# Layers 1 to 3 of a four-layer kernel: the work between layers reordered by halves of the batch, and the last down product in three terms

## What was changed

In layers 0 to 2 it changes the order of the calls: the Hadamard matmuls and their copies come later, `out_rows` of the second half comes before the first half's `qkv_rows`, `residuals(1, 0)` comes after `wkv(1)`, the last expert's `down` and the dense product are done half by half, and layer 3's turns and qkv products follow tile by tile. Layer 3's queries and keys are turned two tiles at a time at four places inside the gate and up loop. The last down product becomes three terms: GpSimd splits the matrix, ScalarE and VectorE split the hidden activations tile by tile into a ring of two buffers.

```diff
--- before.py
+++ after.py
@@ -305,6 +305,7 @@
         DIAGONAL3 = [n for n, (g, h, k) in enumerate(UNITS3) if k == 2 * h]
         GROUPS3 = [[u for u, v in enumerate(UNITS3) if v[0:2] == (m // 2, m % 2)] for m in range(16)]
         LAG3 = 2
+        TURNS3 = {6: (0, 1), 8: (2, 3), 10: (4, 5), 12: (6, 7)}
 
         def blocks_of(u):
 
@@ -321,6 +322,8 @@
         kz = [s_tok[:, :, :].rearrange("p a d -> p (a d)").rearrange("p (c t) -> p c t", c=DC),
               part(arenaB, 5632, DC * T, r="p (c t) -> p c t", c=DC)]
         hid3 = part(arenaB, 8192, NF * T, r="p (f t) -> p f t", f=NF)
+        w_down3_hi = part(arenaC, 2048, NF * D, r="p (f d) -> p f d", f=NF)
+        hid3_hi = [part(arenaD, 5120 + 1024 * q, 1024, r="p (f n) -> p f n", f=NF) for q in range(2)]
         sq3 = part(arenaD, 0, 1024, r="p (q n) -> p q n", q=2)
         step3 = part(small, 820, 256)
         rms = sb("rms", [P, NT, 32])
@@ -405,8 +408,8 @@
 
         SPLIT = [True, True, True, True]
 
-        QKV_BANK = [None, None, (0, 2), (4, 0, 2)]
-        QKV_TURNED = [None, None, (0, 1), (0, 1, 3)]
+        QKV_BANK = [None, None, (0, 2), (4, 0, 6)]
+        QKV_TURNED = [None, None, (0, 1), (0, 1, 1)]
         TURNED_BANK = [(0, 1, 2, 3), (2, 3, 6, 7), (2, 3, 4, 5), (0, 1, 2, 3)]
         S_BANK = [None, (0, 1, 6, 7), (0, 1, 2, 3), (4, 5, 6, 7)]
         XLO = [xlo, xlo, xlo, xlo3]
@@ -764,6 +767,11 @@
                 for t in range(NT):
                     v = qk3[:, t, :].rearrange("p (g e) -> p g e", e=G3)
                     pool.tensor_tensor(v, v, rmsr[:, t, :].unsqueeze(2).to_broadcast([P, 32, G3]), ALU.mult).then_inc(qk_done, 1)
+
+                v, hi = (m.rearrange("p f d -> p (f d)") for m in (w_down3, w_down3_hi))
+                pool.tensor_tensor(r(hi), v, ones[:, 0:1].to_broadcast([P, NF * D]), ALU.mult).then_inc(had_done, 1)
+                pool.wait_ge(had_done, 7)
+                pool.tensor_tensor(r(v), v, rounded(hi), ALU.subtract).then_inc(had_done, 1)
 
                 for u in DIAGONAL3:
                     pool.wait_ge(exp3_done, 2 * u + 2)
@@ -1010,9 +1018,9 @@
                 shared_hidden(1, f)
             shared_rows(1)
 
-            def token_major(lhs, w, first_bank, ready):
-
-                for t in range(NT):
+            def token_major(lhs, w, first_bank, ready, tiles=range(NT)):
+
+                for t in tiles:
                     for c in range(DC):
                         mm = pe.matmul(bank[first_bank + t // 2][:, (t % 2) * D:(t % 2 + 1) * D], lhs[:, c, t * P:(t + 1) * P],
                                        w[:, c, :], start=(c == 0), stop=(c == DC - 1))
@@ -1058,32 +1066,36 @@
                                        w_rwkv[:, 3, c, :], start=(c == 0), stop=(c == DC - 1))
                     mm.then_inc(s_ready, 1)
 
-                turn_xn(1, range(ST))
-                if layers > 2:
+                def hadamard():
 
                     pe.wait_ge(wff3_in, 16)
+                    pe.wait_ge(kr_done, 2)
                     for i in range(4):
                         if i >= 2:
                             pe.wait_ge(had_copied, i - 1)
                         pe.matmul(bank[i % 2][:, :], con[:, C_HAD:C_HAD + P], w_down3[:, 2 * i:2 * i + 2, :].rearrange("p f d -> p (f d)"),
                                   start=True, stop=True).then_inc(had_ready, 1)
-                    pe.wait_ge(had_copied, 4)
+
+                turn_xn(1, range(ST))
                 pe.wait_ge(fold_split, 7)
                 turned(1, 1)
                 rwkv_product(0, 0, (0, 1))
                 rwkv_product(2, 0, (4, 5))
                 rwkv_product(1, 0, (2, 3))
                 turn_xn(1, range(ST, NT))
+                if layers > 2:
+                    hadamard()
+                    pe.wait_ge(had_copied, 4)
                 turned(1, 3)
                 pe.wait_ge(kr_done, 2)
                 rwkv_product(0, 1, (0, 1))
                 pe.wait_ge(kr_done, 4)
                 rwkv_product(2, 1, (4, 5))
+                rwkv_product(1, 1, (6, 7))
                 pe.wait_ge(v1_done, 1)
                 pe.wait_ge(fold_split, 9)
                 for t in range(ST):
                     lin_rows(t, 2 + t // 2)
-                rwkv_product(1, 1, (6, 7))
                 pe.wait_ge(kr_done, 6)
                 pe.wait_ge(rwkv_done, 1)
                 for t in range(ST):
@@ -1091,13 +1103,13 @@
                 pe.wait_ge(kr_done, 8)
                 for t in range(ST, NT):
                     lin_rows(t, 2 + t // 2)
+                pe.wait_ge(rwkv_done, 2)
+                for t in range(ST, NT):
+                    out_rows(t)
                 if layers > 2:
                     turn_xn(2, range(ST))
                     pe.wait_ge(wq_split, 1)
                     qkv_rows(w_qkv2, w_qkv2_hi, 2, range(ST))
-                pe.wait_ge(rwkv_done, 2)
-                for t in range(ST, NT):
-                    out_rows(t)
             if layers > 2:
 
                 turn_xn(2, range(ST, NT))
@@ -1115,10 +1127,10 @@
                                              [m[:, c, b * S:(b + 1) * S] for m in (xnT, xlo)], c == 0, c == DC - 1)
                             mm.then_inc(rdy, 1)
 
-                def down(e, q):
+                def down(e, q, tiles=range(NT)):
                     pe.wait_ge(gu_split, GU0 + 4 * e + 4)
                     pe.wait_ge(down_split, e + 1)
-                    for t in range(NT):
+                    for t in tiles:
                         if t % 2 == 0:
                             pe.wait_ge(e2_done, 8 * e + t + 2)
                         for f in range(DC):
@@ -1141,14 +1153,21 @@
                         mm = pe.transpose(bank[t // 2][:, (t % 2) * 256 + c * P:(t % 2) * 256 + (c + 1) * P],
                                           ctx_tok[:, t, c * P:(c + 1) * P], ident)
                     mm.then_inc(ctxT_ready, 1)
-                down(E2 - 1, 1)
-                pe.wait_ge(ctxT_done, 4)
-                token_major(ctxT, w_dense, 0, s_ready)
+                for b in range(B):
+                    tiles = range(ST * b, ST * b + ST)
+                    down(E2 - 1, 1, tiles)
+                    if b == 0:
+                        pe.wait_ge(ctxT_done, 4)
+                    token_major(ctxT, w_dense, 0, s_ready, tiles)
             if layers > 3:
 
-                turn_xn(3)
+                turn_xn(3, range(ST))
                 pe.wait_ge(wq_split, 2)
-                qkv_rows(w_qkv3, w_qkv3_hi, 3)
+                qkv_rows(w_qkv3, w_qkv3_hi, 3, range(2))
+                pe.wait_ge(e2_done, E20 + 8 * E2)
+                qkv_rows(w_qkv3, w_qkv3_hi, 3, range(2, 3))
+                turn_xn(3, range(ST, NT))
+                qkv_rows(w_qkv3, w_qkv3_hi, 3, range(3, NT))
                 pe.wait_ge(qkv_done, 4 * NT)
 
                 def turn_qk(t):
@@ -1172,10 +1191,9 @@
                             mm = product(pe, bank[2 * i + n % 2][:, :], [m[:, c, f * P:(f + 1) * P] for m in w],
                                          [m[:, c, b * S:(b + 1) * S] for m in (xnT, xlo3)], c == 0, c == DC - 1)
                         mm.then_inc(rdy, 1)
-                    if n >= 6 and n % 2 == 0 and (n - 6) // 2 < 5:
-                        turn_qk((n - 6) // 2)
-                for t in range(5, NT):
-                    turn_qk(t)
+                    if n in TURNS3:
+                        for t in TURNS3[n]:
+                            turn_qk(t)
                 pe.wait_ge(qT_done, NT)
                 pe.wait_ge(kz_done, 2 * NT)
                 pe.wait_ge(silu3_done, 2 * NF)
@@ -1227,11 +1245,13 @@
                         scores3(u)
                     if u >= LAG3:
                         values3(u - LAG3)
-                pe.wait_ge(had_done, 6)
+                pe.wait_ge(had_done, 8)
                 for t in range(NT):
+                    pe.wait_ge(gu_split, GU0 + 4 * E2 + t + 1)
                     for f in range(NF):
-                        mm = pe.matmul(bank[t // 2][:, (t % 2) * D:(t % 2 + 1) * D], hid3[:, f, t * P:(t + 1) * P], w_down3[:, f, :],
-                                       start=(f == 0), stop=(f == NF - 1))
+                        mm = product(pe, bank[t // 2][:, (t % 2) * D:(t % 2 + 1) * D],
+                                     [hid3_hi[t % 2][:, f, :], hid3[:, f, t * P:(t + 1) * P]],
+                                     [w_down3_hi[:, f, :], w_down3[:, f, :]], f == 0, f == NF - 1)
                     mm.then_inc(g3_ready, 1)
                 pe.wait_ge(wgo3_in, 32)
                 pe.wait_ge(norm3_done, 16)
@@ -1592,11 +1612,13 @@
 
             golden_parts = [golden_zone, lambda: golden_pick(0), lambda: golden_pick(1), golden_weights]
 
-            def residuals(layer, b):
+            def residuals(layer, b, between=None):
 
                 dve.wait_ge(s_done, NT // 2)
                 residual(layer, 2 * b)
                 statistics(layer + 1, 2 * b)
+                if between:
+                    between()
```

(97 more changed lines are left out.)

## What the kernel has to compute

```python
n = layernorm(x)
x = x + mixer(n) * silu(ffn(n))
```

```python
layer 0: mixer = attention, 16 heads of 128     ffn = 8 experts of width 1024, top 2, and a shared one
layer 1: mixer = RWKV time mix                  ffn = one scaled linear layer
layer 2: mixer = small attention with rotary    ffn = 8 gated experts of width 256, dense
layer 3: mixer = differential causal attention, 8 heads, two maps of width 16 each:
                 (attn(q1,k1) v - lambda attn(q2,k2) v) wo.T * 0.2,  q, k RMS-normed
         hidden = fwht(silu(n W1.T) * (n W3.T)) / sqrt(1024)     (1024 wide)
         ffn    = hidden W2.T
```

## Baseline

| | |
|---|---|
| median of three executions | 940.62 us (939.65 to 942.65) |
| the profiled execution, own time | 942.85 us |
| its span | 941.1 us |
| TensorE matmul busy | 884.3 us (94%) |
| VectorE busy | 588.9 us (63%) |
| ScalarE busy | 441.5 us (47%) |
| GpSimd busy | 444.2 us (47%) |
| share of TensorE in the chain of waits | 86% |
| mean granted clock of TensorE | 0.976 |

### Its profile

The page is one execution under the profiler, slowest core; times in us unless marked ns, Lnnn a source line. Parts: engine busy times, 40 slices in busy tenths (PEclk is TensorE's granted clock), DMA queues, the critical chain, the costliest instruction groups (busy, mean ns, idle before and its releaser), DMA issues.

```text
span 941.1 us, 15587 instructions
## 1 busy us (share of the span) xinstructions
PE 884.3 (94%) x5496; PEld 739.0 (79%) x5496; DVE 588.9 (63%) x1210; ACT 441.5 (47%) x890; POOL 444.2 (47%) x299
## 2 busy tenths in 40 slices
PE   5999999999999999999999886899999979989998
PEld 4888888888688899999979675678788957856677
DVE  6799898988850264465485744576676674336632
ACT  3666666666621354555343452533343344246610
POOL 5567676766408266466570110059634245026610
PEclk9999999999999999999999988899999989979999
DMA  8101101010043365454031220011120100000001
GB/s 306 34 18 33 33 17 33 17 33 17 0 168 144 114 209 192 153 182 133 29 87 48 105 86 0 1 45 46 33 56 22 56 1 1 1 1 2 3 1 45
DMA packets 22143, 59.02 MB, mean 63 GB/s; under 512 B 2897, under 2 KB 13393, under 8 KB 19025
## 3 DMA queue, kind: packets, MB, share of 16 engines
q1 hardware_dynamic: 20560, 54.20, 17.3%
q0 software_dynamic: 1536, 4.20, 1.4%
HBM read 50.00 MB, written 8.39 MB: 62 GB/s over the span
## 4 chain that ended last, share of the span: by engine, by line
PE 86%; DVE 8%; ACT 3%; issue 2%; POOL 1%; DMA 1%; POOLq 0%; SPq 0%; DVEq 0%; ACTq 0%
PE banks L101 22%; PE banks L102 21%; PE banks L103 21%; PE banks L903 6%; PE banks L1205 3%; PE banks L1233 3%; PE banks L1192 2%; DVE stats L1269 1%; PE banks L1017 1%; DVE banks L1689 1%; DVE x L1264 1%; DVE xn L1280 1%; PE banks L855 1%; DVE arenaC_rounded L1698 1%; PE banks L856 1%
## 5 line engine op out<-in xcount | busy, mean ns | idle before, releaser
L1854 ACT ACTIVATE banks<-banks,small 128x512 f32<-128x512 f32 x128 | 84.9, 663 | 79.7 <-DVE small L1329 79.7
L1329 DVE TENSOR_REDUCE small<-banks 128x1 f32<-128x512 f32 x128 | 86.8, 678 | 10.5 <-PE banks L103 10.5
L101 PE MATMUL banks<-xnT_rounded,arenaD_rounded 128*128 128x512 f32 x224 | 90.2, 403 | 2.9 <-POOL arenaC_rounded L659 1.5
L102 PE MATMUL banks<-s_tok_rounded,arenaD_rounded 128*128 128x512 f32 x224 | 90.6, 404 | 0.0
L103 PE MATMUL banks<-arenaC_rounded,arenaD_rounded 128*128 128x512 f32 (+1 forms) x256 | 89.5, 350 | 0.0
L103 PE MATMUL banks<-xnT_rounded,arenaC_rounded 128*128 128x512 f32 x192 | 77.4, 403 | 0.0
L103 PE MATMUL banks<-xnT_rounded,arenaD_rounded 128*128 128x512 f32 x192 | 75.9, 395 | 0.0
L101 PE MATMUL banks<-arenaC_rounded 128*128 128x512 f32 (+1 forms) x192 | 71.2, 371 | 1.6 <-DVE arenaC_rounded L1458 1.6
L1344 DVE SCALAR_TENSOR_TENSOR arenaC<-banks,small,arenaC 128x512 f32<-128x512 f32 x96 | 71.1, 741 | 0.0
L102 PE MATMUL banks<-arenaD_rounded,arenaC_rounded 128*128 128x512 f32 (+1 forms) x192 | 68.6, 357 | 0.0
L903 PE MATMUL banks<-arenaC,arenaB 128*128 128x256 f32 x256 | 56.6, 381 | 1.5 <-DVE arenaB L1352 0.8
(11 more groups left out here) (389 smaller groups left out, 2577.8 us busy)
## 6 DMA issues: line engine op xcount, KB each, us to landing
arenaD<-in_wexp SPq DMA_DIRECT2D x8, 1060.0 KB, 6.1
arenaD<-in_wexp SPq DMA_DIRECT2D x8, 1024.0 KB, 5.0
arenaC<-in_wqkv SPq DMA_DIRECT2D x16, 384.0 KB, 3.1
arenaD<-in_wexp SPq DMA_DIRECT2D x8, 512.0 KB, 3.6
slots<-arenaB SPq DMA_DIRECT2D x1, 2560.0 KB, 10.0
arenaB<-in_sw SPq DMA_DIRECT2D x1, 2084.0 KB, 7.5
arenaC<-in_wo SPq DMA_DIRECT2D x1, 2048.0 KB, 14.5
arenaC<-slots SPq DMA_DIRECT2D x8, 256.0 KB, 2.8
```

Of the source, the lines that this page charges most:

```text
L101: pe.matmul(o, r(lhs[0]), r(rhs[0]), start=start, stop=False)
L102: pe.matmul(o, r(lhs[0]), r(rhs[1]), start=False, stop=False)
L1329: dve.tensor_reduce(negmax[:, n % 4:n % 4 + 1], bank[3 + n % 4][:, :], AX.X, ALU.max, negate=True).then_inc(max_done, 1)
L1854: act.activation(prob[r], prob[r], ACT.Exp, bias=negmax[:, r:r + 1], accum_out=rowsum[:, r:r + 1]).then_inc(exp_done, 1)
```

## Timing with the edit

Run time went down by 3.6%.

| | before | after |
|---|---|---|
| median | 941.56 us (939.65 to 942.65, four executions) | 907.88 us (905.87 to 909.4, four executions) |
| ratio, with its 95% interval | | 0.9643 (0.9616 to 0.967) |
| the profiled execution, own time | 942.85 us | 905.87 us |
| its span | 941.1 us | 904.1 us |
| TensorE matmul busy | 884.3 us (94%) | 868.0 us (96%) |

The change takes 33.7 us off the median; the two profiled executions are 37.0 us apart, as the changed kernel's profiled execution is the fastest of its four (mean clock 0.996, the others 0.989 to 0.992). Where those 37.0 us lie is read by cutting both spans at the same events of TensorE's program.

What follows compares the result with a forecast made beforehand. TensorE bounds the kernel except at the joints between layers, where it waits for VectorE and restarts at half clock. 940.6 - 21 (joints) - 4.8 (down product) + 1 (early roundings) = 916 us, range 905 to 927.

Steps and rivals of the forecast that it cites:

- the joints: Waits of TensorE into layer 1, around layer 2, at layer 3, before its scores: 26.5 us idle, 12.5 us clock; 21 us back.
- partly bare: One VectorE chain per joint stays partly uncovered: residuals(1,0) starts after wkv(1), turn_xn(3) waits for residuals(2,1); no separate size.
- the discount by half: At the waits between layers, only a little over half of the 39 us of idle time and clock was taken as regained: 21 us.
- its last stretch: Wait before layer 3's scores: 2.7 us of idle time, 2 us expected back; no clock loss counted there.
- the two early roundings: Two roundings for the last down product fall into layer 3's scores and cost them about 1 us.
- The down product: Last down product: 192 matmuls of 256 columns at 0.12 us take 23.0 us instead of 27.8, 4.8 us less.
- The ring: Last down product's two buffers hold: rounding about 1.02 us and subtraction 1.3 us fit under 2.9 us of matmuls per tile.
- The split of the matrix: GpSimd splits the last down matrix in an estimated 9 us, within its wait before the first mask.
- the ring would run in series: Counter-case in the last down product: 6 tiles x 2.3 us, 14 us more.
- The way to a slower kernel: VectorE's in-order queue only shifts the waits, half their gain is lost, buffers run serially: about 944 us; slower given 0.02.

## Afterwards

### Why the prediction came out as it did

The main cause of the 33.7 us (941.56 to 907.88) is the new order of layers 1 and 2: the stretch from the turns that open layer 1 to those behind the last but one expert of layer 2 took 197.4 us instead of 216.0, and with the old order of these two layers alone put back it took 217.6 us again and the kernel 925.4 us. TensorE waited less for VectorE's residual and layer norm (12.1 us less in that stretch), and the products behind the waits no longer ran at 1.2 GHz (some 6 us less).

- **What bounds the kernel.** It said that TensorE bounds it except at the joints, and that it restarts there at half the clock. Right. TensorE's idle time from 520 us to layer 3's first scores went from 30.0 to 11.0 us, and the granted clock in the stretches around the four joints, 0.84, 0.86, 0.74 and 0.94 before, was 1.00 in all of them.
- **How much of the joints comes back.** It priced the joints at 26.5 us of idle time and 12.5 us of clock, 39 us, and took a little over half of both, 21 us, with 13 in layers 1 and 2 and 8 from there to the scores. This is the term that was mis-sized. By the traces 18.6 and 8.7 us came back, 27.3 us. Of these, 19.0 us were idle time, where the forecast share was 14.3 us: in these stages the waits that the reordering left were at most 1.7 us each, so that the chain said to stay "partly bare" was nearly covered. The other 8.3 us are the clock, where the forecast share was 6.7 us. Two errors nearly cancelled in it. The 12.5 us were too high, as they counted a low clock over the whole stretches, also where TensorE had nothing to do; over its busy time the loss was 8.2 us. And the discount by half was wrong, as the clock stayed at 1.00 behind every wait that was left. That the clock is a cost of its own was shown by the old order with nothing but throw-away matmuls added in the waits: the first two waits ended as late as before, and the kernel took 932.6 us instead of 943.6, 11.1 us less by the ratio.
- **The clock in the scores.** It counted none: its last stretch ended at 835 us, and the clock stood at 0.50 from there to 843 us. This is the part that it missed outright. With the added matmuls the scores and values took 64.7 us instead of 68.4, so the clock is worth 3.7 us there; the changed kernel got it in one profiled execution (65.4 us) and only partly in another (67.3 us). The step "the two early roundings cost the scores about 1 us" was right in kind: they cost 0.7 us at full clock, seen when the old down product was put back (64.7 us).
- **The down product.** It forecast 192 matmuls of 0.12 us, 23.0 us for 27.8. Measured 23.23 us. The ring held with room: 1.05 us of rounding and 1.23 us of subtraction under 2.9 us of matmuls a tile, with ScalarE waiting for TensorE. The split of the matrix took 3.6 + 4.6 us on GpSimd where 9 us had been estimated, and GpSimd still idled 26 us before its first mask. The fear that the ring would run in series, 14 us more, did not come true.
- **The way to a slower kernel.** The fear was that mixed_values(1) and wkv(1), put ahead of residuals(1,0) in VectorE's order, would only shift the wait. They did not: layer 2's first products started 8.0 us sooner after the turns of layer 1 than before (40.4 us, it was 48.4), and the second half's followed 11.05 us behind instead of 20.35, because their chain now runs under the first half's products. The time given for this way was off by itself: 916 us with half of the 21 us lost and 14 us more for the ring is 940 us, not 944.

The measured 907.9 us lies in the range of 905 to 927, 8 us under the 916 predicted. In the two profiled executions, layer 0 left out, the kernel became 35.0 us shorter where 24.8 were forecast. Of the 10 us between, 4.7 are waits and 1.6 clock at the joints, and 4.0 lie in the scores (3.7 of clock that was not counted, and roundings 0.3 us cheaper than the 1 us charged); the down product gave 0.2 us less. So about half of the miss is the clock, most of it in the scores, and nearly as much is idle time.

The page "TensorE: Matmul & The Clock Gate" of the Trainium skill warns, in its section "Seeing it yourself", that the trace's clock events have been observed to be unreliable. In this case durations and clock agree: around the joint into layer 1 a 512-column matmul in the chain of waits, the first behind the wait apart, took 0.43 us while the clock stood at 0.50 and 0.23 us from where it rose.

What stays open: how much the turns of queries and keys two tiles at a time bring. In a single profiled execution with the old places the kernel was 4.0 us longer (908.1 against 904.1), but the ratios, 0.9646 with the old places and 0.9643 and 0.9613 in two measurements of the changed kernel, allow anything between nothing and 3 us. The fall of the clock in the scores also happened in two of the five profiled executions that had the new places of these turns, which eats part of this gain. Open is also how the gain in layers 1 and 2 divides between the Hadamard matmuls, the earlier `out_rows` and the later residuals(1,0), as they were only put back together; by the chain of waits the half of it, 9.3 of 18.6 us, lies between the two halves of layer 2's first products.

### What to carry to other kernels

Where the engine with the most work waits at the joints between layers, split the last products of a layer by halves, so that one half's residual and norm run under the other half's matmuls, and give VectorE and ScalarE the order that frees TensorE first. Count such a wait with what it does to the clock behind it: read the granted clock for some 10 us past the wait and price it there, over the time in which the engine works, not over the wait itself (here 8.2 us at the joints, not 12.5). And don't discount it in step with the idle time: here it came back whole, though 11 of 30 us of idle time were left in waits of at most 1.7 us. A product in three terms of rounded operands beat plain float32 here by a sixth (0.12 us three times against 0.217 us twice), as long as the splits fit under it.

### What the runs showed of the hardware

- A wait of TensorE can cost more behind its end than in it: ahead of the scores it was 2.65 us, and the scores behind it lost 3.7 us to a clock of 1.2 GHz, which lasted from about 835 to 843 us though TensorE was at work again, if thinly (from 835 to 839 us, 1.0 to 1.1 us busy in 2 us).
- Matmuls whose results nobody reads, on a constant, keep the clock up: 44 of them, put where TensorE waited, made the old kernel 11 us faster, and its clock stood at 1.00 from layer 1's turns to the last down product.
- The fall is not the same in every execution. With 0.9 us of wait ahead of the scores and two short ones behind it (0.9 and 1.1 us), the same program showed a clock of 1.00 in one execution and 0.50 for some 6 us in another, and the scores took 65.4 and 67.3 us.
- Layer 0, with the same instructions and data, ended between 519.7 and 529.3 us in the eight profiled executions. A difference of some microseconds between two profiles is best looked for there before it is explained.
